# Attention over paged keys: heads in groups of four with stacked fresh keys, and plain f32 score products

**Profile.** How to read it: one execution, slowest core, us unless ns; L and a number is a source line. 1 busy time by engine, 2 the same in 40 slices (tenths; PEclk the granted TensorE clock), 3 DMA queues, 4 the chain that set the end, 5 groups by cost and what they waited for, 6 DMA issues and landing times. The chain is left out here.

```text
span 1234.7 us, 28680 instructions
## 1 busy us (share of the span) xinstructions
PE 1199.3 (97%) x7504; PEld 1042.1 (84%) x7504; DVE 998.4 (81%) x2403; ACT 613.4 (50%) x1465; POOL 815.5 (66%) x918
## 2 busy tenths in 40 slices
PE   7988999999699999999999999999999999999998
PEld 5866888888589999999999999999999998888885
DVE  6399988888799889889889889988989996554555
ACT  4344555555356666666666665666666665000000
POOL 0277988899678878888887887888878785000000
PEclk9999999999789999999999999999999999999999
DMA  6654343332657868678686886877868661646331
GB/s 228 218 161 145 119 147 119 118 111 86 196 165 264 269 219 276 226 258 273 216 270 231 258 271 219 272 228 260 269 220 274 223 227 53 182 133 175 102 102 68
DMA packets 201145, 242.38 MB, mean 196 GB/s; under 512 B 17811, under 2 KB 165779, under 8 KB 199700
## 3 DMA queue, kind: packets, MB, share of 16 engines
q1 hardware_dynamic: 181138, 174.70, 44.1%
q0 software_dynamic: 18432, 67.12, 16.5%
q10 hardware_dynamic: 1538, 0.13, 0.1%
HBM read 202.04 MB, written 39.85 MB: 196 GB/s over the span
## 5 line engine op out<-in xcount | busy, mean ns | idle before, releaser
L776 POOL TENSOR_SCALAR pn<-prob,rtotal 128x544 f32<-128x544 f32 x256 | 258.0, 1008 | 72.0 <-DVE rtotal L844 65.5
L730 ACT ACTIVATE prob<-score,nbias,q_scale 128x544 f32<-128x544 f32 x256 | 215.7, 843 | 130.5 <-DVE nbias L848 129.4
L709 PE MATMUL outT<-pT,v_raw 128*128 128x128 f32 x2048 | 270.6, 275 | 0.0
L709 PEld LDWEIGHTS outT<-pT,v_raw 128*128 128x128 f32 x2048 | 248.8, 192 | 0.1
L836 DVE CUSTOM_DVE_ANT_0 score<-scores,mask 128x544 f32<-128x544 f32 x256 | 184.1, 719 | 55.9 <-PE scores L683 44.9
L821 DVE TENSOR_TENSOR k_lo<-k_raw,k_hi 128x544 fp32r<-128x544 f32 x256 | 195.7, 765 | 0.2 <-issue 0.2
L681 PE MATMUL scores<-k_hi,q_hi 128*128 128x272 f32 x512 | 176.1, 344 | 9.1 <-DVE q_lo L825 8.3
L726 ACT COPY pT<-probsT 128x512 f32<-128x512 f32 x256 | 148.9, 582 | 61.7 <-PE probsT L691 61.0
L172 POOL DMA_INDIRECT v_raw<-in_v_c,row_now x128 | 149.6, 1169 | 34.6 <-issue 22.2
L759 POOL TENSOR_SCALAR k_hi<-k_raw 128x544 fp32r<-128x544 f32 x256 | 169.0, 660 | 4.1 <-POOLq L203 2.6
L467 POOL TENSOR_TENSOR o_raw<-o_raw,v_raw 128x256 f32<-128x256 f32 x160 | 142.4, 910 | 28.4 <-ACT o_raw L426 27.8
(11 more groups left out here) (104 smaller groups left out, 2096.2 us busy)
## 6 DMA issues: line engine op xcount, KB each, us to landing
k_raw<-in_kT SPq DMA_DIRECT2D x512, 128.0 KB
kq_fresh<-o_raw SPq DMA_DIRECT2D x80, 256.0 KB, 2.3
q_raw<-kq_fresh SPq DMA_DIRECT2D x32, 512.0 KB, 4.7
heads_out<-o_out SPq DMA_DIRECT2D x32, 384.0 KB, 2.5
o_raw<-heads_out SPq DMA_DIRECT2D x6, 2048.0 KB, 9.5
wo_raw<-in_w_all SPq DMA_DIRECT2D x11, 1024.0 KB, 5.6
k_raw<-kq_fresh SPq DMA_DIRECT2D x64, 128.0 KB
wo_raw<-in_woT SPq DMA_DIRECT2D x8, 1024.0 KB, 11.5
```

Of the source, the lines that this page charges most:

```text
L709: nc.tensor.matmul(out, v_raw[:, par, c, hd], pT[:, w.slot(2), c * P:(c + 1) * P], start=(c == 0), stop=False)
L730: nc.scalar.activation(prob[:, u.slot(NS), :], score[:, u.slot(2), :], ACT.Exp, bias=nbias[:, u.slot(NS):u.slot(NS) + 1], scale=q_scale[:, ...
L776: nc.gpsimd.tensor_scalar(pn[:, v.slot(NS), :], prob[:, v.slot(NS), :], rtotal[:, v.slot(NS):v.slot(NS) + 1], 1.0, ALU.mult, ALU.mult).the ...
```

**Starting point.**

| | before |
|---|---|
| time, median of 3 runs | 1234.85 us (1234.79 to 1236.52) |
| span of the profiled execution | 1234.7 us |
| PE (TensorE products) busy | 1199.3 us, 97% |
| PEld (weight loads, overlapping PE) | 1042.1 us, 84% |
| DVE (VectorE) | 998.4 us, 81% |
| ACT (ScalarE) | 613.4 us, 50% |
| POOL (GpSimd) | 815.5 us, 66% |
| data moved | 242.38 MB, 196 GB/s on the mean |

**Computes.**

```python
B, S, HID = 32, 32, 512            # batches, fresh tokens
D, HQ, HK = 128, 32, 8             # head size, query heads, key heads
PAGES, PSIZE, NPP = 64, 32, 16     # 16 pages of 32 cached keys
...
q, k, v = x @ Wq.T, x @ Wk.T, x @ Wv.T        # then RMS norm and rope on q and k
k_all = concatenate([k_cache[block_table], k], axis=1)    # 512 cached and 32 fresh keys
v_all = concatenate([v_cache[block_table], v], axis=1)
valid = (cached index < cache_seqlens) or fresh
scores = where(valid, q . k_all * SCALE, -1e30)
o = softmax(scores) . v_all
x = x + o @ Wo.T
x = x + einsum('bct,bcd->bdt', x, W[condition])
```

**Change tried.** The scores of a unit are two plain f32 products of raw queries and raw keys, one over 9 places (288 keys) and one over 8 (256 keys), in place of six products of rounded parts; the rounded parts and the instructions that make them are gone. The mask addition writes its result to the buffer in which ScalarE then exponentiates in place. Four heads share one bank of the value product's output: the cached part is accumulated head by head, and the fresh part of all four heads comes from one product of 4 x 32 stacked fresh values with a block-diagonal tile of probabilities, 512 columns wide. The tile's blocks are copied by ScalarE, and the bank is evicted once per group of four. The waits are counted by unit, pair or group.

```diff
-        self.v_fresh = sb("v_fresh", [2 * S, 2, HK // 2, D])
+        self.v_fresh = sb("v_fresh", [GROUP * S, 2, HK // GROUP, D])
...
-        k_hi = sb("k_hi", [P, NS, KEYS], F32R)
-        k_lo = sb("k_lo", [P, NS, KEYS], F32R)
-        q_hi = sb("q_hi", [P, NS, P], F32R)
-        q_lo = sb("q_lo", [P, NS, P], F32R)
...
-        score = sb("score", [P, 2, KEYS])
...
-        pT_fresh = sb("pT_fresh", [2 * S, 2, P])
+        pT_fresh = sb("pT_fresh", [P, 2, GROUP * P])
         o_out = late.o_out
         SP_ = [s.ps(f"scores{i}", [P, 2, 512]) for i in range(2)]
-        TPa = s.ps("probsT", [P, 5 * P + 384])
+        TPa = s.ps("probsT", [P, CACHED])
+        TPf = s.ps("freshT", [P, 512])
         OP = s.ps("outT", [P, 2, 512])
 
         seq_cast, mask_zero = sem("seq_cast"), sem("mask_zero")
...
+        FIRST = (NPG + 1) // 2
+        AT = 512 - FIRST * PSIZE
+        def scores(i):
+            return SP_[i].rearrange("p a c -> p (a c)")[:, AT:AT + KEYS]
...
-                    wait(sp, qlo_done, before)
-                    wait(sp, khi_done, before)
-                    wait(sp, klo_done, before)
+                    wait(sp, s_done, before(1))
                     load_fresh(nc, sh, kq_f, par, b)
                     load_pages(par, page)
-                    wait(sp, pv_done, before)
+                    wait(sp, fpv_done, before(GROUP))
                     load_fresh_v(nc, sh, v_f, par, b)
-                    store(par, trip * 2 + (par - 2), before)
+                    store(par, trip * 2 + (par - 2), before(GROUP))
...
-                    p2, p4 = u.slot(2), u.slot(NS)
-                    wait(pe, klo_done, u.n(1))
-                    wait(pe, khi_done, u.n(1))
-                    wait(pe, qlo_done, u.n(1))
+                    par, h = (u.j // HK) % 2, u.j % HK
+                    if h == 0:
+                        wait(pe, k_in[par], trips(u) * (16 * PLACES))
+                        wait(pe, q_in[par], trips(u) * 16)
                     wait(pe, max_done, u.n(-1))
-                    for half in range(2):
-                        ks = slice(half * HALF, (half + 1) * HALF)
-                        out = SP_[p2][:, half, 0:HALF]
-                        nc.tensor.matmul(out, q_hi[:, p4, :], k_hi[:, p4, ks], start=True, stop=False)
-                        nc.tensor.matmul(out, q_hi[:, p4, :], k_lo[:, p4, ks], start=False, stop=False)
-                        mm = nc.tensor.matmul(out, q_lo[:, p4, :], k_hi[:, p4, ks], start=False, stop=True)
+                    first, cols = places(h).start, slice(h * PSIZE, (h + 1) * PSIZE)
+                    out = scores(u.slot(2))
+                    for at, many in ((0, FIRST), (FIRST, NPG - FIRST)):
+                        mm = nc.tensor.matmul(out[:, at * PSIZE:(at + many) * PSIZE], q_raw[:, par, h * P:(h + 1) * P],
+                                              k_raw[:, par, first + at:first + at + many, cols], start=True, stop=True)
                     mm.then_inc(s_done, 1)
                 v = u.back(3)
                 if v.within(UNITS):
                     wait(pe, pn_done, v.n(1))
+                    if v.slot(2) == 1:
+                        wait(pe, fresh_evac, pairs(v))
                     wait(pe, pt_evac, v.n())
                     at = v.slot(2) * S
                     for c in range(4):
                         tr = nc.tensor.transpose(TPa[:, c * P:(c + 1) * P], pn[:, v.slot(NS), at + c * P:at + (c + 1) * P], ident[:, :])
+                    tr.then_inc(pt_done, 1)
                     if v.slot(2) == 1:
                         at = (v.slot(NS) - 1) * KEYS + CACHED
                         both = pn[:, :, :].rearrange("p u c -> p (u c)")[:, at:at + 2 * S]
-                        tr = nc.tensor.transpose(TPa[0:2 * S, 4 * P:5 * P], both, ident[:, :])
-                    tr.then_inc(pt_done, 1)
+                        nc.tensor.transpose(TPf[0:2 * S, 0:P], both, ident[:, :]).then_inc(ft_done, 1)
                 w = u.back(4)
                 if w.within(UNITS):
                     par, h = (w.j // HK) % 2, w.j % HK
                     hd = slice(h * D, (h + 1) * D)
                     if h == 0:
                         wait(pe, v_in[par], trips(w) * (16 * VCH))
-                        wait(pe, vf_in[par], trips(w) * 32)
                     wait(pe, pt_evac, w.n(1))
-                    wait(pe, o_evac, w.n(-1))
-                    out = OP[:, w.slot(2), 0:P]
+                    if w.slot(GROUP) == 0:
+                        wait(pe, o_evac, groups(w, -1))
+                    bank = OP[:, groups_slot(w), :]
+                    out = bank[:, w.slot(GROUP) * P:(w.slot(GROUP) + 1) * P]
                     for c in range(4):
-                        nc.tensor.matmul(out, v_raw[:, par, c, hd], pT[:, w.slot(2), c * P:(c + 1) * P], start=(c == 0), stop=False)
-                    wait(pe, fresh_evac, w.n(2 - w.slot(2)))
-                    rows = slice(w.slot(2) * S, (w.slot(2) + 1) * S)
-                    nc.tensor.matmul(out, v_fresh[rows, par, h // 2, :], pT_fresh[rows, (w.j // 2) % 2, :], start=False, stop=True).then_inc(pv_done, 1)
+                        mm = nc.tensor.matmul(out, v_raw[:, par, c, hd], pT[:, w.slot(2), c * P:(c + 1) * P],
+                                              start=(c == 0 and w.slot(GROUP) == 0), stop=False, skip_group_check=True)
+                    mm.then_inc(pv_done, 1)
+                    if w.slot(GROUP) == GROUP - 1:
+                        if h == GROUP - 1:
+                            wait(pe, vf_in[par], trips(w) * (16 * GROUP))
+                        wait(pe, fresh_evac, pairs(w, 1))
+                        nc.tensor.matmul(bank, v_fresh[:, par, h // GROUP, :], pT_fresh[:, groups_slot(w), :],
+                                         start=False, stop=True, skip_group_check=True).then_inc(fpv_done, 1)
...
                     wait(act, pt_done, v.n(1))
+                    wait(act, pv_done, v.n(-1))
+                    nc.scalar.copy(pT[:, v.slot(2), :], TPa[:, :]).then_inc(pt_evac, 1)
                     if v.slot(2) == 1:
-                        wait(act, pv_done, v.n(-3))
-                        nc.scalar.copy(pT_fresh[:, (v.j // 2) % 2, :], TPa[0:2 * S, 4 * P:5 * P]).then_inc(fresh_evac, 2)
-                    wait(act, pv_done, v.n(-1))
-                    nc.scalar.copy(pT[:, v.slot(2), :], TPa[:, 0:4 * P]).then_inc(pt_evac, 1)
+                        if v.static() and v.n() == 1:
+                            act.wait_ge(fresh_zero, 1)
+                        wait(act, ft_done, pairs(v, 1))
+                        wait(act, fpv_done, groups(v, -1))
+                        for i in range(2):
+                            e = v.slot(GROUP) - 1 + i
+                            ev = nc.scalar.copy(pT_fresh[e * S:(e + 1) * S, groups_slot(v), e * P:(e + 1) * P], TPf[i * S:(i + 1) * S, 0:P])
+                        ev.then_inc(fresh_evac, 1)
                 if u.within(UNITS):
                     wait(act, bias_done, u.n(1))
-                    wait(act, pn_done, u.n(-3))
-                    nc.scalar.activation(prob[:, u.slot(NS), :], score[:, u.slot(2), :], ACT.Exp,
+                    nc.scalar.activation(prob[:, u.slot(NS), :], prob[:, u.slot(NS), :], ACT.Exp,
                                          bias=nbias[:, u.slot(NS):u.slot(NS) + 1], scale=q_scale[:, bass.ds(u.n(), 1)],
                                          accum_out=total[:, u.slot(NS):u.slot(NS) + 1]).then_inc(exp_done, 1)
                 w = u.back(4)
-                if w.within(UNITS):
+                if w.within(UNITS) and w.slot(GROUP) == GROUP - 1:
                     par, h = (w.j // HK) % 2, w.j % HK
-                    if h == KEPT:
+                    bank = OP[:, groups_slot(w), :]
+                    if h == GROUP - 1:
                         wait(act, o_sent[par], trips(w, 0) * 16)
-                    wait(act, pv_done, w.n(1))
-                    if w.static() and w.n() == 0:
+                    wait(act, fpv_done, groups(w, 1))
+                    if w.static() and w.n() == GROUP - 1:
                         for o in range(4):
                             act.wait_ge(sh.kqv_sent[o], 16 * CHUNKS * TILES // 4)
-                    if h < KEPT:
-                        dst = sh.o_raw[:, h, bass.ds(batch(w), 1), :].rearrange("p o c -> p (o c)")
+                    if h == GROUP - 1:
+                        dst = sh.o_raw[:, 0:KEPT, bass.ds(batch(w), 1), :].rearrange("p h o c -> p h (o c)")
+                        nc.scalar.copy(dst, bank[:, 0:KEPT * P].rearrange("p (h c) -> p h c", c=P))
+                        nc.scalar.copy(o_out[:, par, 0:(GROUP - KEPT) * P], bank[:, KEPT * P:]).then_inc(o_evac, 1)
                     else:
-                        dst = o_out[:, par, (h - KEPT) * P:(h - KEPT + 1) * P]
-                    nc.scalar.copy(dst, OP[:, w.slot(2), 0:P]).then_inc(o_evac, 1)
```

(86 more changed lines are left out.)

**Forecast.** The prediction took TensorE to bound the attention loop: a net 0.10 us saved per unit, 26 us over 256 units, plus perhaps 5 us at the start, takes 1234.7 us to 1204 us, range 1189 to 1222.

**Effect.** Run time went down by 5.2%.

| | before | after |
|---|---|---|
| time, median | 1235.57 us (1234.79 to 1236.52, 4 runs) | 1170.99 us (1170.77 to 1172.58, 4 runs) |
| span of the profiled execution | 1234.7 us | 1168.9 us |
| PE busy | 1199.3 us | 1138.0 us |
| DVE busy | 998.4 us | 631.3 us |
| ACT busy | 613.4 us | 652.7 us |

The ratio is 0.9482, 95% interval 0.9469 to 0.9496: faster by 64.6 us, where 31 were forecast.

What follows compares the result with a forecast made beforehand.

Steps and rivals of the forecast that it cites:

- TensorE bounds the attention loop, with no wait in it: Attention loop: TensorE never idles inside a unit (batch and key head) of 2.69 us; 256 units are some 700 us.
- A fresh product of 32 rows costs 0.42 us a unit, stacked 0.22, so 0.20 are saved: Fresh values on TensorE: one 512-column product for four heads on 128 rows, 0.22 us per unit instead of 0.42.
- Plain f32 scores cost 0.10 us more a unit: Score products on TensorE: four records cost 0.98 us at most, 0.93 if fixed parts overlap, 0.10 us more than before.
- The net of 0.10 us a unit: TensorE's bill per unit: 0.20 us less for fresh values, 0.10 more for scores; 26 us saved over 256 units.
- The start gives perhaps 5 us: First units, which waited for the splits of queries (8.3 us before the score products): perhaps 5 us saved.
- Taking the splitting off VectorE and GpSimd is worth little, since TensorE does not wait for it: Steady loop: VectorE's and GpSimd's splitting disappears, but no TensorE wait hangs on it, so worth little there.
- The way to a slower kernel: TensorE waiting for raw keys: Raw keys held until the product reads them: 2 us waits in 32 batches would give near 1268 us; slower, chance 0.11.

**Why the prediction was right in its direction and wrong in its size.**

The change took the kernel from 1235.57 to 1170.99 us. **The main cause is that the fresh values of each head are no longer a 32-row product in the middle of TensorE's stream of 128-row products.** With plain f32 scores, each head's fresh product in its place and only its rows changed, 128 rows gave 1178.83 us and 32 rows 1271.42 us. **This gain comes only if VectorE is unloaded too.** The grouping alone (heads in fours with stacked fresh values, scores still products of rounded parts) gave 1229.42 us. The plain f32 scores cost TensorE 0.17 us a unit, and alone gave 1269.12 us, but they take the splitting off VectorE: both together gave 1170.99 us. The two parts are no sum: -6.7 and +33 us apart, -64.6 together.

Point by point:

- *TensorE bounds the attention loop, with no wait in it.* Right. A unit took 2.75 us before and its records' starts add up to it (the forecast's 2.69 is a unit without the transpose of fresh probabilities, which comes once in two units); after, 2.52, again with no wait of a product in the steady loop.

- *A fresh product of 32 rows costs 0.42 us a unit, stacked 0.22, so 0.20 are saved.* This is the step that failed. The two numbers are right (0.42 and 0.215 measured), but the price of the 32-row product does not end with its records. In the two kernels that differ in its rows alone, the eight cached records ahead of it took 0.99 us with 32 rows and 0.90 with 128, the product itself 0.41 and 0.22, the four score records behind it 1.03 and 0.92. All together the 32-row product cost about 0.39 us more than a 128-row one, twice what was counted: 0.09 ahead, 0.19 within, 0.11 behind. The forecast booked what lies outside its records on the neighbours: the 0.98 us of the eight cached records on them, and the first score record, which held TensorE 0.23 us where the others held it 0.12 to 0.13, on the scores (the two lines that follow 602.12 in the timeline before):

```profile
602.35 0.29 PE L682 MATMUL scores<-k_lo,q_hi 128*128 128x272 f32 x1
602.48 0.28 PE L683 MATMUL scores<-k_hi,q_lo 128*128 128x272 f32 x1
```

The Trainium skill, TensorEngine Tiling (Array Packing), section Key Properties, states that changing the tiling mode drains TensorE. The traces agree as far as the neighbours go, 0.09 us ahead of the change to 32 rows and 0.11 behind it.

- *Plain f32 scores cost 0.10 us more a unit.* On the face of the two traces 0.07 (0.92 against 0.85). But the kernel before held a 32-row product between cached values and scores, and that disturbs both. Undisturbed rounded scores stand in the kernel that has the grouping and leaves the low part of the keys out:

```profile
604.25 1.06 PE L743 MATMUL outT<-pT,v_raw 128*128 128x128 f32 x8
605.06 0.37 PE L712 MATMUL scores<-k_hi,q_hi 128*128 128x272 f32 x1
605.27 0.28 PE L713 MATMUL scores<-k_hi,q_hi 128*128 128x272 f32 x1
...
605.90 0.60 PE L724 MATMUL probsT<-ident,pn 128*128 128x128 f32 x4
```

Here, too, the first score record holds 0.21 us, but the eight cached ones ahead of it only 0.81, so that the start between the two kinds is no clean border and only their sum can be compared: 1.65 us with rounded scores (604.25 to 605.90), 1.82 with plain ones (0.90 and 0.92). The price is 0.17 us. The same sum was 1.83 in the kernel before, 0.18 of it due to the 32-row product. The kernel with the f32 scores alone bears the price out: there four score records take 1.02 us, 0.17 x 256 = 43 us less some 7 at the start, and it ran 33 us slower than the kernel before.

- *The net of 0.10 us a unit.* It is 0.23: 0.07 more for the scores, 0.08 less for the cached values, 0.20 less for the fresh ones, and a hundredth or two of reading error. By cause, it is about 0.39 less for the 32-row products and 0.17 more for the plain scores. Times 256 that is 59 us, not 26.

- *The start gives perhaps 5 us.* About right: of the 65.8 us between the two spans, 59 lie in the steady loop, 2.2 ahead of the first score product and 2.6 between it and the first value product. The other 2 us were not placed.

- *Taking the splitting off VectorE and GpSimd is worth little, since TensorE does not wait for it.* True of the kernel before, false of the change. With the grouping alone TensorE's bill fell under VectorE's, VectorE was busy 193 of 200 us, TensorE began to wait, and only 6.7 us were won. With one splitting instruction of VectorE left out on top (and one of the three score terms with it) the time fell to 1165.72 us. So the relief decided whether the grouping's gain could be cashed. The forecast could go by TensorE's bill alone only because the same change unloaded VectorE, and it did not work that out. The wait list before could not show it: an engine with no wait hides how close the next one stands. The share could have: 81% over the span, and near 90% in the loop (175.3 us of 200).

- *The way to a slower kernel: TensorE waiting for raw keys.* It did not happen. No product of TensorE is named among the waits from 400 to 900 us, although the sync queue's share rose from 47.0% to 52.2% there.

**What to carry to other kernels.**

When a product over fewer rows sits in a stream of full ones, measure its price from the start of the neighbours before it to the end of the neighbours behind it, and compare that whole stretch with the same records elsewhere, since a single start between two kinds of record can shift; a small contraction that is padded or stacked to all 128 rows can cost less than the short one. When two engines stand within a few per cent of each other, judge the parts of a change together: here one part alone gained 0.5%, the other alone lost 2.75%, and the two together gained 5.2%. Before calling relief of the second engine worthless, compute the first engine's bill after the change and see which one is then the longer.

**What the runs showed of the hardware that was not expected.**

A product of a quarter of the rows and the same columns held TensorE longer, 0.41 us for its two records against 0.22, and slowed both neighbours. The Trainium skill, TensorE: Matmul & The Clock Gate, section Why this matters for your kernels, says that a single product over 32 rows takes the same time as one over 128. Alternating with 128-row products, as here, it does not; the measurement decides. Whether the two records are slow for their few rows, or because each pair stands between two changes, no run separates. Fewer columns of weights cost nothing: the transpose of fresh probabilities, with 64 in place of 128 (604.07 in the profile after the change), held TensorE 0.10 us, about as long as each of the four full transposes ahead of it (0.11), and the cached values behind it took 0.90 as elsewhere.

VectorE's busy time held waiting that no idle column shows. In the kernel before, the low part of the queries, 128x128, took between 274 and 1600 ns (median 718), and in the kernel with the grouping and rounded scores an instruction on 128x1 took 2.07 us against 0.16 at the median. In the timeline of the kernel before, the long instruction of VectorE

```profile
605.12 1.58 DVE L825 TENSOR_TENSOR q_lo<-q_raw,q_hi 128x128 fp32r<-128x128 f32 x1
```

ends as two instructions of GpSimd are through:

```profile
605.21 0.73 POOL L776 TENSOR_SCALAR pn<-prob,rtotal 128x544 f32<-128x544 f32 x1
605.90 0.65 POOL L759 TENSOR_SCALAR k_hi<-k_raw 128x544 fp32r<-128x544 f32 x1
```

In the kernel after, without the splitting, the same scaling of probabilities by GpSimd took 746 ns on the mean instead of 1008. The Trainium skill, SBUF — State Buffer, section Who interferes with whom, states that a VectorE instruction with two inputs in SBUF and a GpSimd instruction that reads SBUF block each other. The traces agree with it in these cases. One run took one such VectorE instruction away: with the grouping, and the low part of the keys no longer made, GpSimd's scaling fell from 983 to 744 ns on the mean, though GpSimd's own work was unchanged. VectorE's subtraction for the low part of the queries, though, rose from 426 to 785 ns there, so the waiting had in part moved. Nor are two inputs all of it: the cast that makes the high part of the queries has one, and in the kernel before took between 210 and 2273 ns (median 220). The blocking would also say why VectorE, busy for 2.42 us of a unit before, was busy for 2.63 with the grouping alone and did not let the unit get shorter than 2.74 us; that part stays an argument.
